# An eight-core transformer block on Trainium2: the first attention's projections as single fp32 products

## The chip, the cores and the metric

The kernel runs on the 8 cores of one Trainium2 chip. Each core handles one of 8 batch elements and shares nothing with the others. The metric is the device time in microseconds of the slowest core.

## The reference

The input x has the shape (8, 512, 128). Four layers follow one another, each a residual on a layer norm: an attention with 16 heads of 64, a feed-forward of 128 to 512 with sign weights, a chunked attention of 16 heads of 8, and the feed-forward again. The change touches the first attention only:

```
q, k, v = split(layernorm(x) @ w_qkv.T)           # 16 heads of 64 each
fenc = fourier @ w_fproj.T + b_fproj              # the same for every head
q = q * cos + rotate_half(q) * sin + fenc
k = k * cos + rotate_half(k) * sin + fenc
out = softmax(q @ k.T * 64 ** -0.5) @ v
x = x + out @ w_out.T + b_out
```

## The kernel before

Every engine runs an instruction list of its own, and semaphores join them; the order of work is written out by hand. Tokens or features lie on the 128 partitions. The first attention goes through 8 pairs of heads, one pair a step (`step(g)`, g = 0 to 7), and each step through four units of 128 queries.

**Precision.** Most products are made from fp16 halves: an operand is a high part (rounded) and a low part (the residue), and a product is three, high x high, high x low, low x high (`three_products`). So the weights of each pair are scaled by 64 and split: ScalarE rounds them (`act_weights`, L265), VectorE makes the residue (`dve_weights`, L271). The first four pairs are split ahead of step 0, pair g + 4 in step g. The normalized, transposed x is split too (`act_hi`, `dve_lo`).

**One pair.** TensorE makes Q, K and V (`project`, `project_v`). VectorE multiplies Q and K by the cosine table (`times_cos`, L1010). For the sine term each row needs its partner: for pairs 0 and 1 four products of 32 weight columns each, taken with a stride of two, give the partners directly (`project_partners`, L580; `times_both`), for later pairs ScalarE copies Q and K out (`copy_full`, L851) and SyncE moves rows by DMA (`move_partners`), then POOL multiplies (L538). POOL adds the Fourier term (L550) and the cosine term (L553), except for K of pair 0, where VectorE does (`add_rotation`). ScalarE rounds the result (`rotated_hi`, L859), POOL makes its residue (`rotated_lo`, L561). There are two copies of each of the tables cos, sin and four, since those of the query hold the softmax scale.

**One unit.** TensorE makes scores of the high parts (`score`, L672), VectorE their maximum (`maxima`, L1027). TensorE then writes minus the maximum (`shift`, L641) and the full transposed scores (`all_products`, L658) into `turned`, two units deep. ScalarE takes the exponential (`exps`, L835) and rounds it (`probs_hi`, L843), VectorE makes the residue (`probs_lo`, L1035). TensorE multiplies by V (`values`, L698 to L700), VectorE normalizes (`normalise`, L1042 and L1044). `by_heads(g, u)` issues shift, products, the score of the unit two ahead, and the second half of the shift. Later: `turn_out` (L713), `project_out` (L723, four fp32 products of 128 columns). In step g, Q and K of pair g + 2 and V of pair g + 1 are projected.

**Fillers.** `fill` and `keep_clock_up` (L81) are products whose results nobody reads; some stand before and in step 0.

**Other preparations.** `sp_loads` issues the loads in one queue; VectorE's first multiplication waits for all four rotation tables (`tables_in`). `act_later` and `dve_later` prepare the weights of the later layers in small pieces, one a step: signs and absolute values, the mean of |w1| (L326), splits for the chunked attention (L313, L333, L338). `dve_widen` (L389) stands in step 3, and `pool_bias` (L253), which adds the output bias to x, before step 0.

## Time and profile before

| | us |
|---|---|
| median of 3 runs (lowest, highest) | 191.61 (191.12, 192.42) |
| profiled execution | 190.8 |
| its span on the slowest core, core 6 | 189.0 |
| spans of cores 0 to 7 | 187.2, 186.8, 188.8, 186.3, 188.8, 186.6, 189.0, 188.1 |
| busy on core 6: PE, DVE, ACT, POOL | 164.4, 153.3, 136.8, 100.4 |
| POOL's bias addition, L253 | 1.26 |

The profile is one execution on one core; its span is the time from the first to the last instruction, and the profiled execution's own time has 1.8 us more around it. PE is TensorE's products and PEld its weight loads, DVE is VectorE, ACT ScalarE, POOL GpSimd, SP SyncE. Matmuls overlap, so a busy PE is not one at its peak. An fp32 product is two records in the profile. The steps can be told apart by the first cosine multiplication of each, which starts on core 6 at 25.82, 38.31, 51.36, 64.37, 77.48 and 90.18 for steps 0 to 5; step 6 is counted from the end of step 5's last normalization, about 103.04. The granted clock is 1.0 at 2.4 GHz and 0.5 at 1.2 GHz.

### The profile page before, as it was taken

How to read it: one execution, taken by the hardware profiler on the slowest of the kernel's cores; microseconds unless marked ns; L12 is line 12 of the kernel's file. 1: busy time of each engine (PE TensorE's matmuls, PEld its weight loads, DVE VectorE, ACT ScalarE, POOL GpSimd, SP SyncE). 2: the span in 40 equal slices, each digit the busy share in tenths (PEclk: the TensorE clock that was granted, in tenths of full speed). 3: DMA queues.
4: the chain of work that ended last, by engine and by line, in shares of the span. 5: the costliest groups of instructions: out<-in, count | busy, mean ns of one | idle time of the engine just before them, and what ended most of it. 6: DMA issues, size and time to landing. Idle time of an engine off the chain costs nothing.

```text
span 189.0 us, 6487 instructions; the slowest of 8 cores (186.3 to 189.0 us)
## 1 busy us (share of the span) xinstructions
PE 164.4 (87%) x2671; PEld 117.6 (62%) x2671; DVE 153.3 (81%) x279; ACT 136.8 (72%) x222; POOL 100.4 (53%) x110
## 2 busy tenths in 40 slices
PE   2996899889889799798997989999996899997774
PEld 2731246567467476586776778788685566564464
DVE  3559997999997999999999998865668897787432
ACT  3222539979999999899899995865479377554583
POOL 0208998989968969969899716002311040202320
PEclk9999799999999999999999999999999999999999
DMA  4899304012022031030120000000000000000001
GB/s 105 235 302 312 70 0 99 17 45 73 3 52 66 0 76 42 13 89 17 45 73 2 5 3 3 0 3 0 3 0 0 3 0 0 5 3 0 5 0 56
DMA packets 6605, 8.64 MB, mean 46 GB/s; under 512 B 2032, under 2 KB 3728, under 8 KB 6448
## 3 DMA queue, kind: packets, MB, share of 16 engines
q1 hardware_dynamic: 6432, 7.97, 15.6%
q8 instruction: 21, 0.34, 0.7%
q10 hardware_dynamic: 144, 0.26, 0.5%
q14 instruction: 8, 0.07, 0.1%
HBM read 4.82 MB, written 0.26 MB: 27 GB/s over the span
## 4 chain that ended last, share of the span: by engine, by line
DVE 31%; PE 27%; ACT 18%; issue 15%; DMA 4%; SPq 2%; POOL 1%; DVEq 0%; ACTq 0%
DVE ah_neg_max L1027 8%; ACT m_banks L835 6%; DVE ah_pt_lo L1035 6%; DMA aw_sin<-in_sin 4%; DVE ah_cos_part L1010 4%; PE m_banks L1170 3%; ACT ah_pt_hi L843 3%; DVE aw_w_lo L271 3%; ACT ah_qk_full L851 2%; PE m_banks L1415 2%; PE m_banks L81 2%; PE m_banks L1440 2%; PE m_banks L1426 2%; DVE b_neg_max L1766 1%; PE m_banks L658 1%
## 5 line engine op out<-in xcount | busy, mean ns | idle before, releaser
L1035 DVE TENSOR_TENSOR ah_pt_lo<-m_banks,ah_pt_hi 128x1024 f16<-128x1024 f32 x32 | 39.0, 1219 | 4.5 <-ACT ah_pt_hi L843 4.5
L1027 DVE TENSOR_REDUCE ah_neg_max<-m_banks 128x2 bf16<-128x1024 f32 x32 | 38.9, 1214 | 0.7 <-PE m_banks L672 0.5
L835 ACT ACTIVATE m_banks<-m_banks 128x1024 f32<-128x1024 f32 x32 | 32.7, 1021 | 3.3 <-PE m_banks L641 3.3
L843 ACT ACTIVATE ah_pt_hi<-m_banks 128x1024 f16<-128x1024 f32 x32 | 32.8, 1025 | 0.9
L698 PE MATMUL m_banks<-ah_v_hi,ah_pt_hi 128*128 128x65 f16 x256 | 26.6, 195 | 0.7
L698 PEld LDWEIGHTS m_banks<-ah_v_hi,ah_pt_hi 128*128 128x128 f16 x256 | 23.1, 97 | 5.8 <-issue 4.0
L699 PE MATMUL m_banks<-ah_v_lo,ah_pt_hi 128*128 128x64 f16 x256 | 26.5, 192 | 0.0
L700 PE MATMUL m_banks<-ah_v_hi,ah_pt_lo 128*128 128x65 f16 x256 | 26.4, 193 | 0.0
L550 POOL TENSOR_TENSOR ah_sin_part<-ah_sin_part,aw_four 128x512 f32<-128x512 f32 x15 | 19.2, 1278 | 8.4 <-DVE ah_sin_part L1018 7.5
L699 PEld LDWEIGHTS m_banks<-ah_v_lo,ah_pt_hi 128*128 128x128 f16 x256 | 23.4, 98 | 0.1
L700 PEld LDWEIGHTS m_banks<-ah_v_hi,ah_pt_lo 128*128 128x128 f16 x256 | 23.4, 97 | 0.0
L561 POOL TENSOR_TENSOR ah_rot_lo<-ah_cos_part,ah_rot_hi 128x512 f16<-128x512 f32 x16 | 18.9, 1183 | 5.1 <-ACT ah_rot_hi L859 5.1
L553 POOL TENSOR_TENSOR ah_cos_part<-ah_cos_part,ah_sin_part 128x512 f32<-128x512 f32 x15 | 19.7, 1314 | 1.2
L641 PE MATMUL m_banks<-t_unit,ah_neg_max 64*128 64x256 bf16 x128 | 18.0, 277 | 2.1 <-DVE ah_pt_lo L1035 1.9
L538 POOL TENSOR_TENSOR ah_sin_part<-ah_sin_part,aw_sin 128x512 f32<-128x512 f32 x12 | 16.0, 1331 | 3.6 <-DMA ah_sin_part<-ah_qk_full 3.6
L1579 ACT ACTIVATE b_probs_t<-m_banks 128x512 f32<-128x512 f32 x16 | 9.5, 596 | 9.1 <-PE m_banks L1426 9.1
L672 PE MATMUL m_banks<-ah_rot_hi 64*128 64x512 f16 x64 | 12.4, 385 | 2.5 <-ACT ah_rot_hi L859 1.4
L859 ACT ACTIVATE ah_rot_hi<-ah_cos_part 128x512 f16<-128x512 f32 x16 | 10.0, 627 | 6.0 <-POOL ah_cos_part L553 5.3
L641 PEld LDWEIGHTS m_banks<-t_unit,ah_neg_max 64*128 64x128 bf16 x128 | 6.3, 93 | 12.9 <-issue 7.6
L658 PE MATMUL m_banks<-ah_rot_lo,ah_rot_hi 64*128 64x128 f16 x256 | 12.5, 216 | 0.0
L658 PE MATMUL m_banks<-ah_rot_hi,ah_rot_lo 64*128 64x128 f16 x256 | 12.5, 216 | 0.0
L658 PE MATMUL m_banks<-ah_rot_hi 64*128 64x128 f16 x256 | 12.5, 216 | 0.0
(220 smaller groups left out, 432.6 us busy)
## 6 DMA issues: line engine op xcount, KB each, us to landing
ah_sin_part<-ah_qk_full SPq DMA_DIRECT2D x48, 64.0 KB, 2.1
p_w_raw<-in_w_a SPq DMA_DIRECT2D x1, 1152.0 KB, 10.0
aw_cos<-in_cos SPq DMA_DIRECT2D x2, 256.0 KB, 5.0
aw_sin<-in_sin SPq DMA_DIRECT2D x2, 256.0 KB, 6.5
aw_wo<-in_wo_a SPq DMA_DIRECT2D x1, 512.0 KB, 9.3
p_w_raw<-in_w_a SPq DMA_DIRECT2D x2, 192.0 KB, 6.4
m_x_all<-in_x ACTq DMA_DIRECT2D x1, 256.0 KB, 3.4
p_w_raw<-in_w SPq DMA_DIRECT2D x1, 256.0 KB, 9.4
```

Of the source, the lines that this page charges most:

```text
L550: eng.tensor_tensor(sin_of, sin_of, four[:, which, :], ALU.add).then_inc(sin_steps[which], 1)
L553: eng.tensor_tensor(cos_of, cos_of, sin_of, ALU.add).then_inc(rotated[which], 1)
L561: eng.tensor_tensor(rot_lo[:, g.par(), which, :], cos_part[:, g.par(), which, :], rot_hi[:, g.par(), which, :], ALU.subtract).then_inc(rot ...
L641: done = pe.matmul(turned[:, u % 2, h, :, rows], neg_max[rows, u, h:h + 1].to_broadcast([half, P]), unit[rows, rows].unsqueeze(1).to_broad ...
L658: done = pe.matmul(turned[:, u % 2, h, j, :], of_k[rows, par, 1, j * P:(j + 1) * P], of_q[rows, par, 0, q], start=False, stop=False, skip_ ...
L698: pe.matmul(to[:, 0:HEADCOLS], p_hi, v_hi[:, par, j, h, :], start=(j == 0), stop=False)
L699: pe.matmul(to[:, 0:A_HEAD], p_hi, v_lo[:, par, j, h, :], start=False, stop=False)
L700: done = pe.matmul(to[:, 0:HEADCOLS], p_lo, v_hi[:, par, j, h, :], start=False, stop=(j == TILES - 1))
L835: act.activation(turned[:, u % 2, :, :, :], turned[:, u % 2, :, :, :], ACT.Exp).then_inc(exp_ready, 1)
L843: act.activation(pt_hi[:, u, :, :, :], turned[:, u % 2, :, :, :], ACT.Copy).then_inc(pt_hi_ready, 1)
L1027: dve.tensor_reduce(neg_max[:, u, :], scores[:], AX.X, ALU.max, negate=True).then_inc(max_ready, 1)
L1035: dve.tensor_tensor(pt_lo[:, u, :, :, :], turned[:, u % 2, :, :, :], pt_hi[:, u, :, :, :], ALU.subtract).then_inc(pt_split, 1)
```

## The change

- The weights of the first attention are not split any more, nor is x. `act_full` copies the transposed x once as fp32, times 64. Q, K, each V tile and each partner quarter are one fp32 product with the raw weights. `weights_in` waits for their loads.
- One cos, one sin and one Fourier table for query and key. The softmax scale goes into the exponential (`scale=A_SCALE`). The Fourier bias is a 33rd row of its product, and VectorE reads the Fourier term of K of pair 0 from PSUM.
- The loads: 512 KB of tables and the bias are gone, `w1t` and `w2t` stand before the weights of pair 2, and these are in two parts.
- Pair 0 gets an order of its own (`first_step` on TensorE, ScalarE and VectorE). The value of pair 0 is split straight from PSUM (`first_value_hi` on ScalarE, `first_value_lo` on VectorE, not POOL). K of pair 1 is projected behind the first score. The fillers before and in step 0 are gone, those of `finish` read other data.
- The signs and absolute value are taken before step 0 (`act_signs`). The splits for the chunked attention are in steps 4 to 6 on ScalarE and all in step 6 on VectorE, with the mean of |w1| and `dve_widen`; two spreads and a scaling are in step 7 on ScalarE. `pool_bias` moves to step 3.

```diff
+    def act_full(self, act, n):
+        act.wait_ge(self.turned, n + 1)
+        act.activation(self.xt_full[:, self.tokens(n)], self.turn_to(n), ACT.Copy,
+                       scale=self.full_scale).then_inc(self.xt_ready, 1)
...
         sp.dma_start(self.ident[:], d["ident"]).then_inc(self.ident_in, 16)
         sp.dma_start(self.w_raw[:, 0, :], d["w_a"][:, 0, :]).then_inc(self.w_first_in, 16)
-        for to, name in ((self.fourier, "fourier"), (self.w_four, "w_four"), (self.b_four, "b_four")):
+        for to, name in ((self.fourier, "fourier"), (self.w_four, "w_four")):
             sp.dma_start(to[:], d[name]).then_inc(self.four_in, 16)
-        for half in range(2):
-            sp.dma_start(wa["cos"][:, half, :], d["cos"][half]).then_inc(self.tables_in, 16)
-            sp.dma_start(wa["sin"][:, half, :], d["sin"][half]).then_inc(self.tables_in, 16)
+        sp.dma_start(wa["cos"][:], d["cos"]).then_inc(self.cos_in, 16)
+        sp.dma_start(wa["sin"][:], d["sin"]).then_inc(self.sin_in, 16)
         sp.dma_start(self.w_raw[:, 1, :], d["w_a"][:, 1, :]).then_inc(self.w_second_in, 16)
+        sp.dma_start(self.w1t_raw[:], d["w1t"]).then_inc(self.w2t_in, 16)
+        sp.dma_start(self.w2t_raw[:], d["w2t"]).then_inc(self.w2t_in, 16)
+        sp.dma_start(self.w_raw[:, 2:4, :], d["w_a"][:, 2:4, :]).then_inc(self.w_third_in, 16)
+        sp.dma_start(self.w_raw[:, 4:A_PAIRS, :], d["w_a"][:, 4:A_PAIRS, :]).then_inc(self.w_rest_in, 16)
         sp.dma_start(self.b_out[:], d["b_out_a"]).then_inc(self.out_bias_in, 16)
-        sp.dma_start(self.w_raw[:, 2:A_PAIRS, :], d["w_a"][:, 2:A_PAIRS, :]).then_inc(self.w_rest_in, 16)
-        for to, name in ((wa["wo"], "wo_a"), (self.w1_raw, "w1"), (self.w1t_raw, "w1t"), (self.w2t_raw, "w2t"),
...
-    def dve_weights(self, dve, n):
-        raw, hi, lo = self.weights(n)
-        dve.wait_ge(self.w_hi_ready, n + 1)
-        dve.scalar_tensor_tensor(out=lo, in0=raw, scalar=WSCALE, in1=hi, op0=ALU.mult,
-                                 op1=ALU.subtract).then_inc(self.w_split, 1)
+    def weights_in(self, eng, n):
+        eng.wait_ge((self.w_first_in, self.w_second_in, self.w_third_in, self.w_third_in)[n] if n < 4
...
+        wf = self.wf
+        act.wait_ge(self.w2t_in, 16 * 2)
+        act.activation(wf["sign1"][:], self.w1t_raw[:], ACT.Sign).then_inc(self.signs_ready, 1)
+        act.activation(wf["w2"][:], self.w2t_raw[:], ACT.Sign).then_inc(self.signs_ready, 1)
+        act.activation(wf["w2_abs"][:], self.w2t_raw[:], ACT.Abs).then_inc(self.signs_ready, 1)
...
-    prep = Prepare(nc, ctx, raw, d, x_all, ident, minus_half, wa, wf, wb, banks[:, 6, :], banks[:, 2, :])
-    xt_hi, xt_lo = prep.norm.xt_hi, prep.norm.xt_lo
+    early = {(0, Q): side, (0, K): banks[:, 4, :], (0, V): banks[:, 6, :], (1, Q): banks[:, 5, :], (1, K): side}
+    early_partners = {(0, Q): banks[:, 0, :], (0, K): banks[:, 1, :], (1, Q): banks[:, 3, :], (1, K): banks[:, 6, :]}
+    four_bank = banks[:, 2, :]
+    prep = Prepare(nc, ctx, raw, d, x_all, ident, minus_half, wa, wf, wb, banks[:, 6, :], four_bank)
+    xt_full = prep.norm.xt_full
...
         cos_of, sin_of = cos_part[:, par, which, :], sin_part[:, par, which, :]
+        added = four_bank if n == 0 and which == 1 else four[:]
...
-        eng.tensor_tensor(sin_of, sin_of, four[:, which, :], ALU.add).then_inc(sin_steps[which], 1)
+        eng.tensor_tensor(sin_of, added, sin_of, ALU.add).then_inc(sin_steps[which], 1)
...
-                           xt_lo[:]).then_inc(ready, 1)
+            pe.matmul(projected(g, kind), w_raw[:, a, kind * P:(kind + 1) * P], xt_full[:], start=True,
+                      stop=True).then_inc(ready, 1)
         def project_partners(g, kind, ready):
             a, to = g.number, early_partners[(g.number, kind)]
             quarter = A_HEAD // 2
-            products = ((w_hi, xt_hi), (w_hi, xt_lo), (w_lo, xt_hi))
-            for i, (of_w, of_x) in enumerate(products):
-                for own, other in partner_rows:
-                    done = pe.matmul(to[own:own + quarter, :], of_w[:, a, kind, other], of_x[:],
-                                     start=(i == 0), stop=(i == len(products) - 1), skip_group_check=True)
+            for own, other in partner_rows:
+                of_w = w_raw[:, a, slice(kind * P + other.start, kind * P + other.stop, 2)]
+                done = pe.matmul(to[own:own + quarter, :], of_w, xt_full[:], start=True, stop=True,
+                                 skip_group_check=True)
             done.then_inc(ready, 1)
...
                 x = slice(t * P, (t + 1) * P)
-                done = three_products(pe, projected(g, V)[:, t * P:(t + 1) * P], xt_hi[:, x], xt_lo[:, x],
-                                      w_hi[:, a, V, :], w_lo[:, a, V, :])
+                done = pe.matmul(projected(g, V)[:, x], xt_full[:, x], w_raw[:, a, V * P:(V + 1) * P], start=True,
+                                 stop=True)
...
+        def unscored(g, u):
+            shift(g, u, True)
+            all_products(g, u)
+            shift(g, u, False)
+        def first_step():
+            g, nxt, later = at(0), at(1), at(2)
+            unscored(g, 0)
+            score(g, 2)
+            by_heads(g, 1)
+            query(later)
+            unscored(g, 2)
+            values(g, 0)
+            key(later)
+            score(nxt, 0)
+            project_v(nxt)
+            by_heads(g, 3)
+            values(g, 1)
...
-        for g in (at(0), at(1)):
-            if g.at(1):
-                pe.wait_ge(prep.four_k_ready, 1)
-            project(g, Q, proj_ready["q"])
-            project_partners(g, Q, partner_ready[0])
-            project(g, K, proj_ready["k"])
-            if g.at(1):
-                pe.wait_ge(cos_taken[0], 1)
-            project_partners(g, K, partner_ready[1])
-            if g.at(0):
-                project_v(g)
+        project(at(0), Q, proj_ready["q"])
+        project_partners(at(0), Q, partner_ready[0])
+        project(at(0), K, proj_ready["k"])
+        project_partners(at(0), K, partner_ready[1])
+        project_v(at(0))
+        project(at(1), Q, proj_ready["q"])
+        project_partners(at(1), Q, partner_ready[0])
         pe.wait_ge(consts_set, 2)
         score(at(0), 0)
-        keep_clock_up(pe, banks[:, 4, :], w_hi[:, 0, Q, :], xt_hi[:], 3)
+        pe.wait_ge(cos_taken[0], 1)
+        project(at(1), K, proj_ready["k"])
+        pe.wait_ge(v_split, 1)
+        project_partners(at(1), K, partner_ready[1])
         score(at(0), 1)
-        pe.wait_ge(v_copied, 1)
-        fill(banks[:, 6, :], 9)
-        run(pe, step)
+        first_step()
+        for n in range(1, STEPS):
+            step(at(n))
...
         def copy_out(g):
...
+        def first_step():
+            g, nxt, later = at(0), at(1), at(2)
+            exps(g, 0)
+            probs_hi(g, 0)
+            exps(g, 1)
+            probs_hi(g, 1)
+            rotated_hi(nxt, 0)
+            rotated_hi(nxt, 1)
+            copy_full(later, 0, "q")
+            exps(g, 2)
+            probs_hi(g, 2)
+            copy_full(later, 1, "k")
+            value_full(nxt)
+            value_hi(nxt)
+            exps(g, 3)
+            probs_hi(g, 3)
...
+            if g.at(4):
+                prep.act_other_hi(act, 0)
+            if g.at(5):
+                prep.act_other_hi(act, 1)
+            if g.at(6):
+                prep.act_other_hi(act, 2)
+                prep.act_biases(act)
+            if g.at(7):
+                prep.act_spread(act, 0)
+                prep.act_spread(act, 1)
+                prep.act_alpha(act)
             if not nxt.there():
                 copy_sum(g)
...
-        prep.act_weights(act, 0)
-        prep.norm.act_hi(act, 0)
+        prep.norm.act_full(act, 0)
         prep.act_four(act)
-        prep.act_weights(act, 1)
+        act.wait_ge(consts_set, 2)
+        first_value_hi()
         rotated_hi(at(0), 0)
-        act.wait_ge(consts_set, 2)
         rotated_hi(at(0), 1)
-        prep.act_weights(act, 2)
-        value_full(at(0))
-        value_hi(at(0))
-        prep.act_weights(act, 3)
-        run(act, step)
+        prep.act_signs(act)
+        first_step()
+        for n in range(1, STEPS):
+            step(at(n))
...
-        add_rotation(pool, 0, at(1))
-        value_lo(at(0))
-        add_rotation(pool, 1, at(1))
-        prep.pool_bias(pool)
+        for which in range(2):
+            add_rotation(pool, which, at(1))
...
+            dve.scalar_tensor_tensor(out=v_lo[:, 0, :, :, :], in0=early[(0, V)].rearrange("p (t h c) -> p t h c",
+                                                                                          t=TILES, h=2),
+                                     scalar=1.0 / WSCALE, in1=v_hi[:, 0, :, :, 0:A_HEAD], op0=ALU.mult,
+                                     op1=ALU.subtract).then_inc(v_split, 1)
...
+        def first_step():
+            g, nxt, later = at(0), at(1), at(2)
+            maxima(g, 2)
+            probs_lo(g, 0)
+            times_cos(later, 0, "q")
+            maxima(g, 3)
+            times_cos(later, 1, "k")
+            probs_lo(g, 1)
+            maxima(nxt, 0)
+            probs_lo(g, 2)
+            maxima(nxt, 1)
+            normalise(g, 0)
...
                 maxima(nxt, 0)
-            if g.number + 4 < A_PAIRS:
-                prep.dve_weights(dve, g.number + 4)
-            if g.number in prep.dve_pieces:
-                prep.dve_later(dve, prep.dve_pieces[g.number])
-            if g.at(3):
+            if g.at(6):
+                for n in range(3):
+                    prep.dve_other_lo(dve, n)
+                prep.dve_alpha(dve)
                 between.dve_widen(dve)
...
         prep.norm.dve_moments(dve, 0)
-        prep.dve_weights(dve, 0)
         prep.norm.dve_apply(dve, 0)
         dve.wait_ge(prep.ident_in, 16)
         dve.tensor_copy(unit[:], ident[:]).then_inc(consts_set, 1)
-        prep.norm.dve_lo(dve, 0)
-        prep.dve_four(dve)
         times_both(at(0), 0, "q")
-        prep.dve_weights(dve, 1)
         times_both(at(0), 1, "k")
         add_rotation(dve, 1, at(0))
-        times_both(at(1), 0, "q")
+        first_value_lo()
+        times_cos(at(1), 0, "q")
         maxima(at(0), 0)
+        times_sin(at(1), 0)
+        maxima(at(0), 1)
         times_both(at(1), 1, "k")
-        prep.dve_weights(dve, 2)
-        maxima(at(0), 1)
-        prep.dve_weights(dve, 3)
-        run(dve, step)
+        first_step()
+        for n in range(1, STEPS):
```

## Rows read from the trace of the kernel before

In windows, the columns are the stretch, its length, busy time and instruction count of PE, PEld, DVE, ACT and POOL, the mean granted clock, the DMA share and GB/s. The stretches of the first group are: from the first score to step 1, step 3, step 4, step 6, step 7. In timelines, they are start, busy us, engine, line, operation, what is written and read, and the count; brackets hold the idle time before and who ended it.

**Rows 1.** Windows from one step's first cosine multiplication to the next, core 6.

```profile
19.03:38.31 19.28, 17.91 (x242) 9.67 (x242) 17.74 (x19) 13.72 (x20) 18.13 (x16) 0.91 0.18 44
...
64.37:77.48 13.11, 11.63 (x240) 8.35 (x238) 13.04 (x17) 12.86 (x19) 11.27 (x10) 1.00 0.17 43
77.48:90.18 12.70, 11.47 (x232) 8.73 (x232) 12.63 (x16) 11.93 (x18) 10.97 (x10) 1.00 0.18 45
...
103.04:114.47 11.43, 10.85 (x231) 8.91 (x226) 10.61 (x15) 11.14 (x16) 6.58 (x8) 1.00 0.02 4
114.47:126.79 12.32, 11.48 (x240) 9.72 (x240) 9.49 (x14) 8.69 (x10) 2.51 (x9) 1.00 0.01 3
```

**Rows 2.** Chain of waits, first score: start, length in us, what.

```profile
12.65 0.69 DVE ah_cos_part L1010
...
15.74 1.70 DVE ah_sin_part L550
...
17.46 0.70 DVE ah_cos_part L553
...
18.25 0.64 ACT ah_rot_hi L859
...
19.03 0.41 PE m_banks L672 x2
```

**Rows 3.** Timeline of DVE: the instructions that are removed or moved.

```profile
7.05 1.11 DVE L136 TENSOR_SCALAR pn_normed<-m_x_all,pn_moments,pn_rstd 128x128 f32<-128x128 f32 x4
...
24.33 1.56 DVE L271 SCALAR_TENSOR_TENSOR aw_w_lo<-p_w_raw,aw_w_hi 128x384 f16<-128x384 f32 x1
...
47.96 0.67 DVE L326 TENSOR_REDUCE m_alpha<-p_w_raw 128x4 f32<-128x512 f32 x1
...
72.99 0.55 DVE L271 SCALAR_TENSOR_TENSOR aw_w_lo<-p_w_raw,aw_w_hi 128x384 f16<-128x384 f32 x1
73.45 1.30 DVE L389 TENSOR_SCALAR t_bv_wide<-t_bv 128x128 f32<-128x128 f32 x1
...
86.09 1.36 DVE L333 SCALAR_TENSOR_TENSOR p_lo_once<-p_wk_b_raw,m_k_hi 128x128 f16<-128x128 f32 x1
...
110.86 0.28 DVE L338 SCALAR_TENSOR_TENSOR m_v_lo<-p_wv_b_raw,m_v_hi 128x128 f16<-128x128 f32 x1
```

**Rows 4.** Timeline of PE: fp16 groups, fp32 products, what follows each.

```profile
8.79 1.12 PE L277 MATMUL m_banks<-p_fourier,p_w_four 32*128 32x512 f32 x2 [0.24 <-DMA p_b_four<-in_b_four]
...
10.05 0.38 PE L73 MATMUL m_banks<-pn_xt_hi,aw_w_hi 128*128 128x512 f16 x1
...
78.94 0.38 PE L73 MATMUL m_banks<-pn_xt_hi,aw_w_hi 128*128 128x512 f16 x1 [0.35 <-issue]
...
79.68 0.28 PE L641 MATMUL m_banks<-t_unit,ah_neg_max 64*128 64x256 bf16 x2
...
87.30 1.16 PE L723 MATMUL m_banks<-aw_wo,ah_ot 128*128 128x128 f32 x8 [0.57 <-ACT ah_ot L880]
...
88.30 0.19 PE L698 MATMUL m_banks<-ah_v_hi,ah_pt_hi 128*128 128x65 f16 x1
...
151.01 0.42 PE L1440 MATMUL m_banks<-b_probs_t,t_v_cols 128*32 128x128 f32 x8
```

**Rows 5.** Page, costliest groups: count, then busy us and mean ns.

```profile
L1035 DVE TENSOR_TENSOR ah_pt_lo<-m_banks,ah_pt_hi 128x1024 f16<-128x1024 f32 x32 | 39.0, 1219 | 4.5 <-ACT ah_pt_hi L843 4.5
```

**Rows 6.** Timeline of ACT: a split, an absolute value, idle time.

```profile
71.05 0.53 ACT L265 ACTIVATE aw_w_hi<-p_w_raw 128x384 f16<-128x384 f32 x1
71.47 0.63 ACT L307 ACTIVATE m_w_abs<-p_w2t_raw 128x512 f32<-128x512 f32 x1
...
121.41 1.01 ACT L835 ACTIVATE m_banks<-m_banks 128x1024 f32<-128x1024 f32 x1 [0.81 <-PE m_banks L641]
```

**Rows 7.** Source line L723, weight loads: ns min/median/max.

```profile
L723 PEld LDWEIGHTS m_banks<-aw_wo,ah_ot x32: 186/192/192, 87.3 to 119.7; 128*128 128x128 f32 x32
```

**Rows 8.** Window of step 3 on core 7.

```profile
62.42:76.60 14.18, 11.70 (x238) 8.67 (x236) 14.11 (x17) 12.95 (x19) 12.72 (x12) 0.96 0.16 39
```

More of the change, by code:

```diff
@@ new lines, in act_four, with act_signs, act_other_hi @@
+        act.activation(self.wa["four"][:], self.four_bank, ACT.Copy).then_inc(self.four_ready, 1)
+    def act_signs(self, act):
+        wf = self.wf
[3 more added lines that the diff above has]
+        act.activation(wf["w2_abs"][:], self.w2t_raw[:], ACT.Abs).then_inc(self.signs_ready, 1)
+    def act_other_hi(self, act, n):
+        raw, hi, _, scale = self.to_split[n]
+        if n == 0:
+            act.wait_ge(self.later_in, self.LATER)
+        act.activation(hi, raw, ACT.Copy, scale=scale).then_inc(self.other_hi_ready, 1)
@@ new lines, in act_biases, with act_alpha @@
+    def act_biases(self, act):
+        wb = self.wb
+        act.activation(wb["qk_bias"][:], self.bias_raw[:], ACT.Copy, scale=BSCALE).then_inc(self.bias_scaled, 1)
+        act.wait_ge(self.bias_scaled, 1)
+        for which in range(2):
+            act.activation(wb["low_bias"][:, which, :], wb["qk_bias"][:, which, :], ACT.Identity,
+                           scale=wb["low_rows"][:, which:which + 1])
+    def act_alpha(self, act):
+        wf = self.wf
+        act.wait_ge(self.alpha_reduced, 1)
+        act.activation(wf["alpha1"][:], wf["alpha1"][:], ACT.Copy, scale=1.0 / DIM)
@@ L416, in first_attention @@
 def first_attention(nc, ctx, raw, d, x_all, ident, minus_half, banks, wa, wf, wb, f1, between):
-    w_hi, w_lo, wo, cos, sin, four = (wa[k] for k in ("w_hi", "w_lo", "wo", "cos", "sin", "four"))
+    wo, cos, sin, four = (wa[k] for k in ("wo", "cos", "sin", "four"))
     STEPS = A_PAIRS
@@ L537, in rotate @@
         at_least(eng, rotated[which], g.number)
-        eng.tensor_tensor(sin_of, sin_of, sin[:, which, :], ALU.mult).then_inc(sin_steps[which], 1)
+        eng.tensor_tensor(sin_of, sin_of, sin[:], ALU.mult).then_inc(sin_steps[which], 1)
         add_rotation(eng, which, g)
@@ L690, in values @@
                 pe.wait_ge(v_split, g.number + 1)
+                if g.first():
+                    pe.wait_ge(sin_steps[1], 3)
             pe.wait_ge(pt_split, 4 * g.number + u + 1)
@@ L988, in pool_program @@
             rotated_lo(pool, at(0), which)
-        add_rotation(pool, 0, at(1))
-        value_lo(at(0))
-        add_rotation(pool, 1, at(1))
-        prep.pool_bias(pool)
+        for which in range(2):
+            add_rotation(pool, which, at(1))
         run(pool, step)
```

168 lines of the change are left out of this document (68 added, 100 removed).

## The prediction

> **What bounds the kernel now.** I read the windows cut at the steps first, then the chain of waits from the start to the first score, then the timeline of each engine around the edited lines. The reader should see two different regimes.
>
> In steps 1 to 5 VectorE is full: 13.04 us busy of 13.11 in step 3, 12.63 of 12.70 in step 4 [rows 1]. But the others are close behind: PE 11.63, ACT 12.86, POOL 11.27 in step 3. So relief for VectorE alone soon meets the next engine. Steps 6 and 7 (11.43 and 12.32 us) are not filled by VectorE: 10.61 and 9.49 busy [rows 1].
>
> Before step 1 the chain is one of latencies. The DMAs of four rotation tables hold the first multiplication until 12.65; a contended addition of 1.70 follows, another of 0.70, the ScalarE rounding, and the first score starts at 19.03 [rows 2]. From there to the first multiplication of step 1 at 38.31 are 19.28 us, in which VectorE is busy 17.74, and TensorE's granted clock is 0.91 in the mean, so for a stretch it was on the lower level of 1.2 GHz although filler products ran [rows 1].
>
> **Part 1, to the first score.** Gone: the split of the first weights ahead of the normalization (that began at 7.05 [rows 3], and I let it start 0.3 earlier), the low half of x (a ScalarE result, then a VectorE subtraction, before TensorE could start), a 0.5 KB bias load for whose landing the Fourier product waited [rows 4], and 512 KB of table loads. On TensorE the Fourier product (1.12 us from 8.79) now follows the transposes directly, from about 8.3, so the Q product starts at 9.3 in place of 10.05 [rows 4].
>
> The price of the fp32 product: a group of three fp16 products of 512 columns takes 79.68 - 78.94 = 0.74 us to the next work. One fp32 product of 512 columns is two records and 1.12 us from first start to last end, 640 ns mean each [rows 4]; less the tail that the next work covers, 0.95. So +0.2 for Q and for K. For V, four fp32 products of 128 columns are the shape of the output projection: 88.30 - 87.30 = 1.00 us [rows 4], against about 0.74, as the fp16 V products stream the same column count: +0.25. A partner group is four products on 32 columns each. The nearest row is four fp32 products of that shape and 128 columns, eight records inside 0.42 us [rows 4]: four in a row would need about 4 x 0.25, as in the output projection. They run side by side, so I take 0.95 per group for them too; the other end is 4 x 0.95 = 3.8.
>
> TensorE: Q 9.3, partners 10.25, K 11.2, partners 12.15, V 13.1 to 14.1, Q of pair 1 and its partners to 16.0. VectorE: the first multiplication at about 10.4 with no table to wait for; sin of K can start when its partners are done, 13.2, and takes 0.7 [rows 2]; the Fourier addition at 13.9 reads one operand from PSUM and I price it at 0.7, the length of every multiplication of that form, in place of 1.70; the last addition 0.7 gives 15.3, ScalarE's rounding 0.64, score at **16.1, 2.9 earlier**. The bound on the addition: 0.7 to 1.7, so 1.9 to 2.9. First what the rows show: the same addition between two SBUF operands took 1.70 [rows 2] while POOL was adding, and a split of two SBUF operands took 0.55 once and 1.56 another time [rows 3]. The Trainium skill, "SBUF — State Buffer", section "Who interferes with whom", says that a VectorE instruction with two SBUF inputs contends with a GpSimd one that reads SBUF, and one with a single SBUF input does not; by it the addition costs 0.7.
>
> The ScalarE sign functions (three of 0.63) now stand before the first exponential. They wait for two loads of 256 KB that were moved up; as much as these is gone from the tables ahead, so they land near where the last table did, 12.6 [rows 2]. ScalarE is free at about 16, done by 18, and the first exponential's operand comes near 19.7: hidden, with 1.7 to spare. The second pair's weights, used at 14.1, have less ahead of them than before. The SyncE queue has two issues fewer; nobody waits for it before pair 2's moves.
>
> **Part 2, first score to step 1.** VectorE loses three splits that took 1.1 to 1.6 each here under POOL's contention (the longest 1.56 [rows 3]): about 4.2. Its 17.74 become 13.5. New waits come in: the partners of K(1) wait for the V split (now VectorE, about 15.9, so no stall), the second score stands behind two fp32 groups (16.5 to 18.3), the score of unit 3 waits for a maximum that stands behind K(1)'s multiplications, and the K product of pair 2 waits for a ScalarE copy queued behind two roundings. What is queued there: on TensorE the scores of pair 1, on VectorE the residue of unit 1 behind the K multiplication. Playing this through with 1.2 us for each maximum and residue [rows 5], VectorE reaches step 1 at about 33.4 to 34, that is 17.3 to 17.9 after the first score: 4 of these are waits. I take 17.9: **1.4 earlier**. Ends: nothing gained (waits eat all), and 4.2 (none new). Parts 1 and 2: -4.3.
>
> **Part 3, steps 1 to 7.** TensorE: +0.2 +0.2 +0.25 = +0.65 per step that projects all three. Step 3: 11.63 + 0.65 = 12.3; steps 4 and 5 about 12.1 to 12.3. VectorE: step 3 loses a split of 0.55 and a widening of 1.30: 11.2; step 4 loses 1.36: 11.3 [rows 1, 3]. ScalarE loses 0.53 for the split [rows 6] and 0.63 for a sign: 11.7. POOL takes over in step 3 the bias addition that stood ahead of step 0, 1.3 in the table of the profile: 12.5. So the bound moves from VectorE to TensorE and POOL at 12.3 to 12.5, and TensorE never runs without gaps in these steps (1.5 us in step 3). I take 12.6: -0.5 in each of steps 1 to 3, -0.1 in 4 and 5: -1.7. Ends: -1.2 per step (VectorE and ScalarE were the only bounds) and 0.
>
> Step 6 now holds all that was spread out: two residues of 0.28 (the uncontended one) to 1.36, the reduction of 0.67, the widening of 0.28 (as many elements) to 1.30 [rows 3]. POOL is idle for half of this step (6.58 of 11.43 [rows 1]), so near the low end: about 1.8, up to 4.7. VectorE has 0.8 idle there, which takes some: +1.0. In step 7 ScalarE gets two spreads of 0.63 and a small one, ahead of an exponential before which it idles 0.81 [rows 6]: +0.5. If that idle time is gone, +1.4.
>
> First what the row shows: an fp32 weight load is 192 ns per record, hidden behind the products of 1.00 us per four [rows 4, 7]. The Trainium skill, "TensorE: Matmul & The Clock Gate", section "Weight-path perf modes — Fast Weight Load (FWL) and DoubleRow", says that the fast load is off for fp32 weights. As a mechanism here: if the loads of V (eight of 192 ns) were exposed, V would cost 1.5, not 1.0, and the step's TensorE work 12.8, the fourth rival below. The output projection's rows speak against it: the same eight loads, and 1.00 in all.
>
> **Sum.** -4.3 - 1.7 + 1.0 + 0.5 = -4.5. The profiled execution took 190.8 (189.0 span and 1.8 around it), so 186.3; the median of the runs is 0.8 above it, so **187.1 us**.
>
> **Rivals.**
> - More is freed than I allow: steps 1 to 5 run at 11.9, part 2 gives 2.0: -4.9 - 3 x 1.15 - 2 x 0.85 + 1.0 = -9.0, 182.6. For it: VectorE and ScalarE fall to 11.2 and 11.7. Against it: TensorE's 12.3. Chance 0.12.
> - The clock. The fillers are gone and TensorE has gaps of about 1 us between 16 and 26. A half-rate stretch in the steps cost core 7 14.18 us in place of the 13.11 of core 6 [rows 1, 8]: 1.1. Earlier, TensorE's fillers took the loss; now fp32 products would, up to 1.7. One or two stretches on the slowest core: 188.8. Chance 0.17.
> - VectorE's relief is worth nothing, as POOL's rotation and TensorE hold the steps at 13: no -1.7: 188.8. Chance 0.10.
> - Exposed fp32 loads, +0.5 per group of V and steps 1 to 5 above 13, or part 2's waits eat its gain and more: 189.4. Chance 0.13.
> - The slower side: fp32 partner products with a stride of two columns do not run side by side. Three groups stand before the first score, each 3.8 in place of 0.95: +8.6, and the sum is +4.1: 195.7. It decides from about 3 us per group. Against it: the eight records in 0.42 us [rows 4]; what speaks for it is only that those have no stride. Chance 0.05.
> - The change does not do what it says: the four-pass fp32 product is one instruction in the source and two records here, so this is excluded by the row.
>
> My forecast (186 to 188.4) has 0.43. A change under 1%, 1.9 us, is about what a measurement of this kernel cannot tell from none. Faster by more: the forecast, the first three rivals nearly whole and half of the fourth, 0.84; within 1%: 0.10; slower 0.06. The range leaves out the far end of the first rival and the last one: 183.8 to 190.2.
>
> **What would show it.** Right: first score near 16.1, no DMA wait at the first multiplication, the K addition near 0.7, step 1's first multiplication at 33 to 35, fp32 partner groups of four overlapping, steps 1 to 3 near 12.6 with TensorE's busy time above VectorE's, step 6 near 12.4. Wrong: partner groups above 2 us, a granted clock of one half over several stretches after 16 us, or a step 7 that grows by more than 1.5 us.

## The result and the profile after

The changed kernel took 200.75 us (median of 4 runs, 199.87 to 204.88) beside 191.37 of the kernel before (191.12 to 192.42): a ratio of 1.0464, 95% interval 1.0388 to 1.0539. Forecast were 187.1 us and a range of 183.8 to 190.2. The prediction was wrong, in its sign too. I call an execution "low" if at least two of its cores had a mean granted clock under 0.9: the kernel before was low in 3 of the 63 executions that stand beside the experiments below, and the ratios leave low executions out, except where a kernel is low in all of them, as here.

First the cores of the profiled execution (199.87 us), then two rows of its page (span in 40 slices; for the clock, 9 is full or nearly so).

```profile
core 0: 197.8 us, clock 0.847
...
core 6: 195.2 us, clock 0.847
core 7: 196.7 us, clock 0.848
```

```profile
PE 183.3 (93%) x2588; PEld 132.0 (67%) x2588; DVE 143.7 (73%) x270; ACT 136.2 (69%) x213; POOL 97.2 (49%) x109
...
PEclk9998888888888888888888888888888888889999
```

All eight cores are at 0.84 or 0.85 in the mean; before it was 0.99 to 1.00. The next windows, of core 6, show that this is one long stretch and neither of the usual two levels (1.2 and 2.4 GHz): 0.81 of 2.4 GHz from about 17 us, in the fp32 work ahead of the second score, to about 176 us, far into the second attention. On the other cores it begins between 13.2 us (core 3) and 17.3 us (core 1), on each ahead of its second score (worked out, like the other starts of a fall below, from windows of 1 us).

```profile
8.00:16.00 8.00, 7.85 (x42) 2.39 (x40) 5.07 (x8) 2.87 (x6) 3.37 (x3) 1.00 0.98 304
16.00:20.00 4.00, 3.93 (x42) 1.54 (x40) 3.13 (x4) 1.31 (x3) 3.16 (x4) 0.86 0.40 92
20.00:36.00 16.00, 13.59 (x188) 8.26 (x189) 12.69 (x16) 12.58 (x16) 10.66 (x9) 0.81 0.14 34
36.00:176.00 140.00, 138.12 (x2163) 104.08 (x2162) 110.58 (x197) 107.55 (x164) 74.80 (x84) 0.81 0.09 21
176.00:184.00 8.00, 6.19 (x75) 3.93 (x73) 5.17 (x21) 3.91 (x8) 2.40 (x4) 0.99 0.01 2
```

The windows that answer to [rows 1], core 6: first score to step 1, step 3, step 4, step 6, step 7. Here and on core 2 below, steps 6 and 7 are counted from one normalization to another (L1103); the last window of [rows 1] ends 1.35 us behind that point, which was at 125.44:

```profile
114.09 0.42 DVE L1044 TENSOR_TENSOR ah_heads_out<-m_banks,ah_inv_sum 128x256 f32<-128x256 f32 x1
...
125.44 0.42 DVE L1044 TENSOR_TENSOR ah_heads_out<-m_banks,ah_inv_sum 128x256 f32<-128x256 f32 x1
```

```profile
15.89:34.62 18.73, 16.25 (x198) 8.89 (x200) 14.54 (x18) 12.80 (x17) 12.56 (x11) 0.82 0.21 50
...
61.38:74.76 13.38, 13.38 (x234) 9.66 (x233) 11.69 (x15) 11.86 (x17) 10.63 (x10) 0.81 0.17 42
74.76:89.33 14.57, 14.57 (x242) 10.83 (x242) 11.85 (x16) 13.16 (x19) 13.13 (x12) 0.81 0.16 39
102.95:115.21 12.26, 12.26 (x237) 10.34 (x232) 11.57 (x18) 11.35 (x19) 5.44 (x7) 0.81 0.02 4
115.21:127.68 12.47, 12.13 (x234) 10.13 (x233) 9.02 (x13) 9.43 (x14) 2.69 (x9) 0.81 0.01 3
```

VectorE is relieved as intended (step 3: 11.69 us busy in place of 13.04), but TensorE is now busy in all of each step, 13.38 of 13.38 us. The first score comes at 15.89 (19.03 before) and step 1 at 34.62 (38.31), so 3.7 us are gained there; by the last normalization but one they are lost (127.68 against 125.44), and the low clock in the feed-forward part and the second attention adds 4 more: the span of core 6 is 195.2 against 189.0.

### The profile page after: what moved, and what is told of

The parts are those of the page before. It is cut to its first block, busy times and chain, and to the rows that moved or that the text cites. A ratio compares the mean times of both kernels' runs of the same rounds, so it can differ in the third digit from the quotient of the medians.

```text
span 197.8 us, 6303 instructions; the slowest of 8 cores (195.2 to 197.8 us)
## 1 busy us (share of the span) xinstructions
PE 183.3 (93%) x2588; PEld 132.0 (67%) x2588; DVE 143.7 (73%) x270; ACT 136.2 (69%) x213; POOL 97.2 (49%) x109
## 4 chain that ended last, share of the span: by engine, by line
PE 85%; DVE 5%; ACT 3%; issue 3%; DMA 2%; POOL 1%; DVEq 0%; ACTq 0%
PE m_banks L655 12%; PE m_banks L566 9%; PE m_banks L638 6%; PE m_banks L697 6%; PE m_banks L615 5%; PE m_banks L81 5%; PE m_banks L699 4%; PE m_banks L669 4%; PE m_banks L698 4%; PE m_banks L1240 4%; PE m_banks L722 3%; PE m_banks L741 3%; PE m_banks L1510 2%; PE m_banks L1485 2%; PE m_banks L575 2%
## 5 line engine op out<-in xcount | busy, mean ns | idle before, releaser
L850 ACT ACTIVATE m_banks<-m_banks 128x1024 f32<-128x1024 f32 x32 | 32.4, 1013 | 11.1 <-PE m_banks L638 10.6
L697 PE MATMUL m_banks<-ah_v_hi,ah_pt_hi 128*128 128x65 f16 x256 | 29.4, 204 | 0.0
L699 PE MATMUL m_banks<-ah_v_hi,ah_pt_lo 128*128 128x65 f16 x256 | 29.1, 202 | 0.0
L698 PE MATMUL m_banks<-ah_v_lo,ah_pt_hi 128*128 128x64 f16 x256 | 29.1, 201 | 0.0
L697 PEld LDWEIGHTS m_banks<-ah_v_hi,ah_pt_hi 128*128 128x128 f16 x256 | 25.4, 102 | 4.3 <-issue 3.8
L698 PEld LDWEIGHTS m_banks<-ah_v_lo,ah_pt_hi 128*128 128x128 f16 x256 | 26.0, 104 | 0.1
L699 PEld LDWEIGHTS m_banks<-ah_v_hi,ah_pt_lo 128*128 128x128 f16 x256 | 26.0, 103 | 0.0
L546 POOL TENSOR_TENSOR ah_sin_part<-aw_four,ah_sin_part 128x512 f32<-128x512 f32 x15 | 19.0, 1268 | 9.8 <-DVE ah_sin_part L1069 8.8
L557 POOL TENSOR_TENSOR ah_rot_lo<-ah_cos_part,ah_rot_hi 128x512 f16<-128x512 f32 x16 | 18.4, 1159 | 9.0 <-ACT ah_rot_hi L875 9.0
L566 PE MATMUL m_banks<-pn_xt_full,p_w_raw 128*128 128x512 f32 x32 | 20.4, 725 | 0.2 <-issue 0.2
L638 PE MATMUL m_banks<-t_unit,ah_neg_max 64*128 64x256 bf16 x128 | 19.6, 302 | 0.3
L1055 DVE TENSOR_TENSOR ah_cos_part<-m_banks,aw_cos 128x512 f32<-128x512 f32 x16 | 11.0, 690 | 10.7 <-PE m_banks L566 10.7
```

What stands on the lines that cost most here:

```text
L546: eng.tensor_tensor(sin_of, added, sin_of, ALU.add).then_inc(sin_steps[which], 1)
L566: pe.matmul(projected(g, kind), w_raw[:, a, kind * P:(kind + 1) * P], xt_full[:], start=True, stop=True).then_inc(ready, 1)
L638: done = pe.matmul(turned[:, u % 2, h, :, rows], neg_max[rows, u, h:h + 1].to_broadcast([half, P]), unit[rows, rows].unsqueeze(1).to_broad ...
L697: pe.matmul(to[:, 0:HEADCOLS], p_hi, v_hi[:, par, j, h, :], start=(j == 0), stop=False)
L698: pe.matmul(to[:, 0:A_HEAD], p_hi, v_lo[:, par, j, h, :], start=False, stop=False)
L699: done = pe.matmul(to[:, 0:HEADCOLS], p_lo, v_hi[:, par, j, h, :], start=False, stop=(j == TILES - 1))
```

## The same kernel at full clock

The changed kernel ran again on another chip, unchanged. In the profiled execution cores 6 and 7 alone were low:

```profile
core 2: 184.1 us, clock 1.000
...
core 6: 197.3 us, clock 0.848
core 7: 196.5 us, clock 0.847
```

Same program, same execution: 13.2 us between cores 2 and 6, for the clock alone (12.4 to 14.8 between any of the six cores at 1.0 and either of the two). Core 2 therefore shows what the edits are worth without it. Its windows: first score to step 1, steps 1 to 5, step 6, step 7.

```profile
17.95:35.42 17.47, 14.13 (x198) 7.91 (x200) 14.37 (x17) 12.47 (x17) 11.63 (x11) 1.00 0.14 35
35.42:49.03 13.61, 12.52 (x256) 9.27 (x256) 11.65 (x15) 11.75 (x16) 13.22 (x12) 1.00 0.17 42
49.03:61.14 12.11, 11.76 (x240) 8.61 (x235) 11.60 (x16) 11.47 (x16) 11.80 (x10) 1.00 0.19 47
61.14:72.94 11.80, 11.75 (x240) 8.61 (x234) 11.44 (x15) 11.47 (x16) 11.13 (x10) 1.00 0.19 47
72.94:85.62 12.68, 12.19 (x226) 8.97 (x221) 11.62 (x15) 12.47 (x19) 12.29 (x12) 1.00 0.18 45
85.62:97.64 12.02, 11.91 (x248) 9.47 (x248) 11.22 (x13) 11.29 (x17) 11.18 (x10) 1.00 0.18 45
97.64:109.64 12.00, 11.40 (x242) 9.60 (x237) 11.55 (x17) 11.66 (x19) 7.12 (x9) 1.00 0.01 4
109.64:120.52 10.88, 10.16 (x229) 8.38 (x227) 8.98 (x13) 8.82 (x13) 2.41 (x9) 1.00 0.01 3
```

Step 1 starts 2.9 us earlier than in [rows 1]. The span, 184.1, is 4.9 below that of the slowest core before; the sum of the prediction said 4.5. That the two are so near is in part luck, as the account of its terms below shows.

## Experiments

**Which part lowers the clock.** Four kernels on one chip, built on the kernel before, with its order, tables and loads.

late_fp32, fp32 projections in pairs 2 to 7:

```diff
+    def in_full(a):
+        return a >= 2
...
+            if in_full(a):
+                pe.matmul(projected(g, kind), w_raw[:, a, kind * P:(kind + 1) * P], xt_full[:], start=True,
+                          stop=True).then_inc(ready, 1)
```

> The kernel before, with the Q, K and V projections of pairs 2 to 7 as single fp32 products of the raw weights; all splits are still computed, pairs 0 and 1 stay with fp16. Theory start (the run of fp32 products ahead of the first score brings the granted clock to 0.81, the dense work behind it holds it there): clock 0.99 to 1.0, 191 to 194 us. Theory steps (the fp32 products inside the steps bring it down): clock near 0.85, falling after 25 us, about 200 us. Theory density (any busier TensorE does it): near 0.85 as well.

192.19 us, ratio 1.0007 (0.9962 to 1.0051), 1 of 10 executions low (204.84).

early_fp32, the same with `return a < 2`, partner groups too:

> The kernel before, with the projections and partner products of pairs 0 and 1 alone as single fp32 products; splits still computed. Theory start: clock near 0.85 from about 15 us to the end of the attention, about 199 us. Theory steps: clock 0.99 or more, 191 to 193 us. Theory density: 0.99 or more, since the steps are as before.

193.11 us, 1.0055 (1.0026 to 1.0084), 1 of 10 low. TensorE idles up to 1.08 us ahead of its first fp32 query product there, waiting for the copy of x, and on six of the eight cores the granted clock then stands at 0.50 for about 3.4 us between 10.6 and 16.5 us, while the fp32 groups run.

all_fp32, `return True`, the splits left in place:

> The kernel before in its own order, with its tables, splits and fillers, and all projections of the first attention as single fp32 products. Every theory that blames the products: clock near 0.85, about 200 to 204 us, as VectorE's splits are still there. If the reordering or the missing fillers were the cause instead: clock 0.99, about 194 us.

193.94 us, 1.0069 (1.003 to 1.0108), 4 of 10 low, on 2 to 6 cores, at 201 to 203 us.

four_fp16, a fourth fp16 product, the low halves with each other:

```diff
+    pe.matmul(out, stat_lo, mov_hi, start=False, stop=False)
+    return pe.matmul(out, stat_lo, mov_lo, start=False, stop=True)
```

> The kernel before with a fourth fp16 product, low times low, in each projection of the first attention: as many columns streamed as the fp32 product's four passes. Theory density: clock near 0.85, about 200 us. Theory fp32 (the number format, not the columns): clock 0.99 or more, 191 to 194 us.

192.31 us, 1.001 (0.9979 to 1.0041), 0 of 10 low. With fp32 in one half of the projections, 1 of 10 low cannot be told from the kernel before, low in 1 of 31 on this chip; with fp32 in both, 4 of 10 is more. That none of 10 is low with a fourth fp16 product speaks against more TensorE work as the cause. But the two runs with fp32 in pairs 0 and 1 are a weak test of it: all_fp32 idles and then stands at 0.50 like early_fp32, on seven cores, and the changed kernel has no such stretch. How often the changed kernel is low on this chip was not run.

**The parts of the change.** On the chip of the section above. after_again, unchanged:

> The changed kernel once more, beside the others on one chip. If the granted clock of 0.81 belongs to the kernel: clock near 0.85 on all cores and about 200 us in nearly every run. If it belonged to the chip or the hour: clock 0.99 and about 186 us, what the prediction's sum gives.

199.23 us, 4 of 5 executions low, always in pairs of cores (0 and 1, 2 and 3, and so on): one, two or three pairs. The fifth, all cores at 1.0, took 185.68.

pairs01_fp16, the change's order, table set and loads, but pairs 0 and 1 in three fp16 products of split operands:

```diff
+    def in_halves(a):
+        return a < 2
...
+            if in_halves(a):
+                three_products(pe, projected(g, kind), w_hi[:, a, kind, :], w_lo[:, a, kind, :], xt_hi[:],
+                               xt_lo[:]).then_inc(ready, 1)
```

> The changed kernel with its order, tables and loads, but pairs 0 and 1 projected in three fp16 products of split weights as before; the steps keep the fp32 products. Theory start (the unbroken run of fp32 products ahead of the first score brings the clock down): clock 0.99 or 1.0, 186 to 189 us. Theory steps, or any theory of the sum of the load: clock near 0.85, about 200 us.

184.51 us, ratio 0.9634 (0.9616 to 0.9652), 0 of 4 low.

pairs27_fp16, the reverse (`a >= 2`):

> The changed kernel with pairs 2 to 7 projected in three fp16 products of split weights, splits in the steps as before; pairs 0 and 1 stay with fp32. Theory start: clock near 0.85, about 201 us. Theory steps: clock 0.99, about 189 us.

195.53 us, 3 of 4 low, the fourth 187.96. So the fp32 products of pairs 0 and 1 bring the low clock, and fp16 steps do not end it. The traces show the place too: the clock falls at 14.1 to 14.5 us on cores 2, 3, 6 and 7 here, about 3 us ahead of their first scores (17.60 on core 2), and at about 14.5 on cores 6 and 7 of after_again. But pairs01_fp16 changes more than the format: three fp16 products take less of TensorE's time than one fp32 product (0.73 us to the next start in place of 1.06), and TensorE idles 1.35 us ahead of the first score.

zero_x, with x scaled by zero when it is copied for the projections. It leaves out the first attention's result: all its projections are zero; instructions and waits are unchanged.

```diff
         act.activation(self.xt_full[:, self.tokens(n)], self.turn_to(n), ACT.Copy,
-                       scale=self.full_scale).then_inc(self.xt_ready, 1)
+                       scale=0.0).then_inc(self.xt_ready, 1)
```

> The changed kernel with the copy of the normalized x scaled by 0, so that every projection of the first attention multiplies zeros and Q, K are the Fourier term alone, V zero: the same instructions on other values, the output of that attention is left out. If the current that the values draw decides (theory load): clock 0.99 to 1.0 and about 185 us. If only the instructions count: near 0.85, 200 us.

186.01 us, 0.9714 (0.9697 to 0.9731), 0 of 4 low. The same fp32 instructions, close behind each other, leave the clock at 1.0 if the values are zero.

**Format or closeness.** A third chip. broken_run, two gaps among the fp32 groups:

```diff
+        pe.wait_ge(sin_steps[0], 1)
         project(at(0), K, proj_ready["k"])
         project_partners(at(0), K, partner_ready[1])
+        pe.wait_ge(sin_steps[1], 1)
         project_v(at(0))
```

> The changed kernel with two waits added on TensorE ahead of the first score: the key products of pair 0 wait for the first sine multiplication of the query, and its value products for that of the key, so the unbroken run of fp32 products gets two gaps of about 0.6 and 1 us. Theory start as worded so far (an unbroken run of fp32 products ahead of the first score brings the granted clock to 0.81): clock 1.0 on most cores and 185 to 187.5 us. Rival, the fp32 products themselves (format and values) trip it, gaps or not: cores at 0.84 to 0.85 in most runs and 196 us or more.

187.45 us, 0.9798 (0.9757 to 0.9838), 0 of 4 low. TensorE, core 2 (no core shows the clock at 0.50 ahead of 32 us):

```profile
11.02 1.07 PE L575 MATMUL m_banks<-pn_xt_full,p_w_raw 128*32 128x512 f32 x8
12.90 1.12 PE L566 MATMUL m_banks<-pn_xt_full,p_w_raw 128*128 128x512 f32 x2 [0.82 <-DVE ah_sin_part L1071]
13.95 1.07 PE L575 MATMUL m_banks<-pn_xt_full,p_w_raw 128*32 128x512 f32 x8
15.84 1.16 PE L615 MATMUL m_banks<-p_w_raw,pn_xt_full 128*128 128x128 f32 x8 [0.81 <-DVE ah_sin_part L1071]
```

own_fp16, pairs01_fp16 with only the partner groups back in fp32, by dropping the `in_halves` branch in project_partners:

> The changed kernel with query, key and value products of pairs 0 and 1 in three fp16 products of split operands, and only the partner groups (four fp32 products side by side in four column groups) in fp32. If the partner groups are what trips the clock: cores at 0.85 and 196 us or more in at least half of the runs. If the full-width fp32 products trip it, or only both in one run do: clock 1.0 and 184 to 186 us.

197.95 us, 3 of 4 low, the fourth 185.36.

partners_fp16, the reverse, by dropping that branch in project and project_v:

> The reverse: partner groups of pairs 0 and 1 in fp16 products of split operands, query, key and value products in fp32. If the full-width fp32 products trip the clock: cores at 0.85 and 196 us or more in at least half of the runs; if the partner groups do: clock 1.0 and 184 to 186.5 us. If both kinds add up, this run and its reverse lie between, each with fewer such runs than the changed kernel.

187.81 us, 0.9816 (0.9775 to 0.9856), 0 of 4 low. But its first fp32 product also had an idle stretch ahead of it, here on core 2, and then took 2.05 us in place of 1.12, at a clock of 0.50:

```profile
8.46 1.12 PE L300 MATMUL m_banks<-p_fourier,p_w_four 33*128 33x512 f32 x2
10.85 2.05 PE L604 MATMUL m_banks<-pn_xt_full,p_w_raw 128*128 128x512 f32 x2 [1.27 <-ACT pn_xt_full L157]
```

```profile
10.80:14.20 3.40, 3.35 (x14) 0.79 (x14) 0.69 (x1) 0.31 (x1) 0.00 (x0) 0.50 1.01 323
```

Cores 1, 3 and 7 had such a stretch as well. So this run, like early_fp32 and all_fp32, tells little of what fp32 products at full clock do.

pairs01_fp16_again:

> The version with the change's order, table set and loads, pairs 0 and 1 in split fp16 and fp32 projections in the steps only, once more with five rounds: 184 to 185 us, a ratio of 0.96 to 0.966 and clock 1.0 in all runs if theory start holds; if a lone run at 0.85 turns up here too, as in one of ten for fp32 in the steps alone, it is 196 us or more in that run.

184.94 us, 0.9662 (0.963 to 0.9695), 0 of 6 low.

**Separating idle time from format.** A fourth chip. wide_fp32, partners in fp16, the idle 1.27 us removed by copying the unsplit x first:

```diff
         prep.act_weights(act, 0)
+        prep.norm.act_full(act, 0)
         prep.norm.act_hi(act, 0)
         prep.act_four(act)
-        prep.norm.act_full(act, 0)
...
+        project(at(0), K, proj_ready["k"])
         project_partners(at(0), Q, partner_ready[0])
-        project(at(0), K, proj_ready["k"])
```

> Partner groups of pairs 0 and 1 in fp16 products of split operands; query, key and value products in fp32, and without the idle 1.27 us that stood ahead of the first query product in the run before of this kind (the unsplit x is copied first, and query and key products stand back to back). If the partner groups' fp32 products trip the clock: 1.0 and 184 to 187.5 us as before. If it was that idle time which spared it: cores at 0.85 and 196 us or more in at least half of the runs.

199.78 us, 1.0442 (1.0387 to 1.0496), 4 of 4 low, on all cores.

gap_first, the changed kernel with one gap (0.69 us measured) ahead of the fp32 run:

```diff
+        pe.wait_ge(prep.four_ready, 1)
         project(at(0), Q, proj_ready["q"])
```

> The changed kernel with one wait alone added: the first query product waits for ScalarE's copy of the Fourier product, some 0.9 us of idle TensorE, and all fp32 products of pairs 0 and 1 follow unbroken. If any idle time ahead of or in the run prevents 0.8125: clock 1.0, 186 to 187.5 us. If the gaps must lie between the fp32 groups, as in the broken run: cores at 0.85 and 197 us or more in at least half of the runs.

200.45 us, 1.0479 (1.0413 to 1.0544), 4 of 4 low, on all cores.

after_third, unchanged:

> The changed kernel once more, unchanged, as the control of this chip: both theories expect 0.81 on some cores in most runs and 199 us. If it stays at 1.0 and 185.7 us, this chip doesn't tell the other two apart.

199.62 us, 1.0435 (1.0381 to 1.0488), 4 of 4 low, on all cores. So full-width fp32 products are enough on this chip, and my reading that the partner groups are the cause falls: either kind does it (own_fp16 and wide_fp32, each on one chip). The clock of wide_fp32 falls on core 2 within this window, ahead of the first score and of every fp32 product of the steps:

```profile
13.00:16.00 3.00, 2.94 (x22) 1.28 (x21) 2.86 (x5) 0.71 (x2) 2.71 (x2) 0.84 0.99 286
```

A gap ahead of the run does not help on this chip.

**Both cures beside a control.** A fifth chip. after_fourth, unchanged:

> The changed kernel unchanged, as the control of this chip: on three chips so far its clock fell to 0.8125, on all cores of two of them, on two to six cores in most runs of the third. All theories expect 199 us in most runs here; at 185.7 us this chip tells nothing apart.

186.64 us, 0.9777 (0.9743 to 0.9811), 0 of 4 low by the mean. The windows of core 2 show why the chip is informative nonetheless:

```profile
8.00:16.00 8.00, 8.00 (x42) 2.98 (x44) 4.05 (x6) 2.19 (x4) 2.55 (x2) 1.00 0.97 290
16.00:20.00 4.00, 3.85 (x24) 0.81 (x18) 3.12 (x5) 2.31 (x5) 3.03 (x3) 0.89 0.55 142
20.00:30.00 10.00, 8.39 (x120) 4.65 (x114) 7.16 (x9) 7.52 (x9) 6.57 (x6) 0.81 0.06 14
30.00:36.00 6.00, 5.12 (x90) 3.92 (x92) 5.84 (x9) 3.94 (x6) 3.91 (x4) 0.91 0.29 70
36.00:176.00 140.00, 130.39 (x2261) 97.83 (x2255) 117.55 (x225) 112.18 (x180) 79.03 (x90) 1.00 0.09 21
```

The clock falls to 0.81 at the same place, at 17.6 us, and comes back after 15 us. Cores 0, 1 and 3 do the same, with falls from 17.4 to 18.4 us; cores 4 to 7 fall at about 16.2 and come back after 7.5 us. So here the cores of one die go together. The means of all eight cores, 0.98 or 0.99, are the same in all four executions.

broken_fourth, broken_run on this chip:

> The run with the two gaps of 0.8 us between the fp32 groups, on this chip. If gaps between the groups prevent 0.8125: 1.0 and 187.5 us again. If the chip of the first such run was only a less sensitive one: cores at 0.85 and 198 us or more.

187.49 us, 0.9821 (0.9787 to 0.9856), 0 of 4 low. The same stretches, core 2, no fall at all:

```profile
16.00:20.00 4.00, 3.94 (x22) 1.77 (x22) 3.17 (x5) 2.71 (x6) 1.51 (x2) 1.00 0.52 125
20.00:30.00 10.00, 7.90 (x127) 4.42 (x126) 7.83 (x9) 6.45 (x9) 7.13 (x7) 1.00 0.01 2
30.00:36.00 6.00, 4.76 (x68) 3.00 (x66) 5.14 (x6) 4.54 (x7) 3.22 (x3) 1.00 0.32 79
```

fp16_fourth, pairs01_fp16 on this chip:

> Pairs 0 and 1 in split fp16, steps in fp32, on this chip. If full-width or partner fp32 products before the first score are what trips the clock: 1.0 and 184 to 185.5 us, a ratio of 0.96 to 0.97, even where the control falls on all cores. If the fp32 products of the steps trip it too on a sensitive chip: cores at 0.85 and 196 us or more.

184.94 us, 0.9682 (0.9642 to 0.9723), 0 of 4 low, every core at 0.999 or more in the profiled execution.

**Together.** The changed kernel was low in 12 of 17 executions: all of the first run, 8 of 9 on two chips after it, none on the fifth chip, where its clock fell for 7.5 to 15 us only. pairs01_fp16 was low in 0 of 14 on three chips, with a ratio of 0.963 to 0.968: it beats both kernels. broken_run was low in 0 of 8 on two. Neither of the two ran on the fourth chip, where the fall was hardest.

## Why the prediction was wrong

**The failed step** is the rival named the clock. It counted one or two stretches on the lower level of 1.2 GHz, at 1.1 to 1.7 us, because TensorE would have gaps after 16 us. It looked for the clock to fall from too little work, and the sum itself held nothing for the clock. What came is a fall to 0.81 from dense fp32 work on real values, held for about 160 us, worth 13.2 us between two cores of one execution. No rival of mine held such a thing. The rows of before could not show it: their means of 0.91 and 0.96 [rows 1, 8] come from stretches at 1.2 GHz, and no stretch stood at 0.81.

Shown: the fall starts in the fp32 work of pairs 0 and 1 ahead of step 1 (pairs01_fp16 lacks it, pairs27_fp16 has it, and on all 46 cores that show a fall in a trace it begins between 13.2 and 18.7 us, ahead of the second score); it depends on the values (zero_x, 0 of 4 low beside 4 of 5); either kind of fp32 group can bring it (own_fp16, wide_fp32); two gaps of 0.8 us between the groups prevent it on a chip where the control falls on all cores (broken_fourth). Less firm: one gap ahead of the groups does not prevent it (gap_first), but that was on another chip, the one with the hardest fall; and the count of products alone does not bring it (four_fp16, 0 of 10). Not shown: whether it is the format as such, or how closely TensorE's work is packed, since every kernel that was never low on real values had waits or shorter products in this stretch; and why the values matter. The Trainium skill, "TensorE: Matmul & The Clock Gate", section "Seeing it yourself", describes a limiter that lowers the clock of a whole die to 13/16 once three of its cores run dense products, depends on the data, and holds it while the load lasts. By the level (0.81) and by zero_x the runs agree, and in after_fourth the cores of one die went together; the die does not fit after_again, which had cores 6 and 7 alone at 0.85, and the hold does not fit after_fourth, which came back within the same steps.

The other steps, by core 2 of after_again at full clock and core 6 of the first run:

- **Part 1**, the first score at 16.1, 2.9 earlier: 15.89 on core 6. TensorE and VectorE there, to be read against [rows 2, 4]:

```profile
7.57 1.12 PE L272 MATMUL m_banks<-p_fourier,p_w_four 33*128 33x512 f32 x2
8.62 1.13 PE L566 MATMUL m_banks<-pn_xt_full,p_w_raw 128*128 128x512 f32 x2
9.68 1.07 PE L575 MATMUL m_banks<-pn_xt_full,p_w_raw 128*32 128x512 f32 x8
10.68 1.12 PE L566 MATMUL m_banks<-pn_xt_full,p_w_raw 128*128 128x512 f32 x2
```

```profile
9.79 0.69 DVE L1055 TENSOR_TENSOR ah_cos_part<-m_banks,aw_cos 128x512 f32<-128x512 f32 x1 [2.57 <-PE m_banks L566]
...
13.66 0.69 DVE L546 TENSOR_TENSOR ah_sin_part<-m_banks,ah_sin_part 128x512 f32<-128x512 f32 x1
```

  Four partner products side by side take 1.00 us to the next start (0.95 forecast; the serial rival's 3.8 is out), a query or key product 1.06. The first multiplication waits for TensorE and no longer for a DMA, and the addition with one PSUM operand takes 0.69 in place of 1.70. But 0.7 of the 3.1 us gained on core 6 is luck: x landed that much earlier in this execution (the statistics start at 3.46, before at 4.17), which no edit touches. From the Fourier product to the score it is 8.32 us against 10.24 [rows 2, 4], 1.9 gained and not the 2.4 I had (8.3 to 16.1). And core 6 was a poor sample for this part: before, only cores 2 and 6 waited for the tables. On the six others the same stretch took 8.98 or 8.99, as on core 0:

```profile
8.25 1.12 PE L277 MATMUL m_banks<-p_fourier,p_w_four 32*128 32x512 f32 x2
...
10.67 0.69 DVE L1010 TENSOR_TENSOR ah_cos_part<-m_banks,aw_cos 128x512 f32<-128x512 f32 x1
...
17.24 0.39 PE L672 MATMUL m_banks<-ah_rot_hi 64*128 64x512 f16 x2 [0.63 <-ACT ah_rot_hi L859]
```

  There the edits gain 0.3 to 0.7. On core 2 of after_again the first score came at 17.95, 1.1 us earlier than in [rows 2].
- **Part 2**, 17.9 us from score to step 1: 17.47 at full clock, and 18.73 at 0.82.
- **Steps 1 to 5**, 12.6 each in 1 to 3: 13.61, 12.11, 11.80, then 12.68 and 12.02. Together 2.1 us less than before, where I had 1.7. Step 1 is slower than forecast, with POOL busy 13.22, and step 4 as forecast; 2, 3 and 5 are faster.
- **Step 6**, +1.0: 12.00 against 11.43, +0.6. The five small VectorE instructions of this step (one residue of 0.28 was there before) took 0.28 three times, 0.68 and 0.22, all at the uncontended end. **Step 7**, +0.5: from normalization to normalization 10.88 against 11.35, a gain of 0.5. The two spreads cost nothing where ScalarE had idled 0.81 [rows 6]; what gained the 0.5 is not shown.
- **Exposed fp32 loads**: the value group takes 1.00 us to the next start (12.73 to 13.73 on core 6), so they stay hidden. **Relief worthless** is out as well.

The sum was -4.5, and -4.9 was measured on core 2, where the clock stayed: part 1 gave 1.1 (forecast 2.9), part 2 1.8 (1.4), steps 1 to 5 2.1 (1.7), step 6 cost 0.6 (1.0) and step 7 gained 0.5 (cost 0.5). So the near hit is luck in part: part 1 fell 1.8 short, and the other terms made up for it. The miss in size and sign is the clock.

## What to carry to other kernels

Ahead of a change that replaces fp16 products by fp32 ones, on all cores and without gaps, give a lower clock over the whole dense part a price and a chance of its own: here 13 us of 184, more than twice the gain. Read the granted clock of every core first; a TensorE that becomes busy in all of a step with the same instructions is a sign of its clock. If it falls, keep the first dense run in fp16 or put waits between its groups, and judge it on several chips. And read a start-up wait on all eight cores before a gain is priced from it: the table wait of core 6 stood on two of eight.
